# A cross-attention and RWKV kernel: the search for the softmax shift over 128 keys in four rounds instead of 32 keys in one

## The chip, the cores and the metric

The kernel runs on one core of a Trainium2 chip. The metric is the device time of one execution in microseconds. A core has five engines with queues of their own: TensorE (PE, matrix products; its weight loads are listed as PEld), VectorE (DVE), ScalarE (ACT), GpSimd (POOL) and SyncE (SP, which here issues DMAs). Each engine works off its instructions in order and waits on semaphores that others raise. TensorE's results go to PSUM, 8 banks of 512 float32 numbers in each of 128 partitions.

## What is computed

There are 8 batch elements of 256 tokens and 256 channels, each with a context of 1,601 tokens.

```python
# L0: grouped-query cross-attention, 32 query heads, 8 key/value heads, head size 8
q = x @ Wq + bq;  k = ctx @ Wk + bk;  v = ctx @ Wv + bv
scores = einsum('bkgld,bksd->bkgls', q, k) / sqrt(8) + mask     # mask is 0 here
attn = softmax(scores, axis=-1)
x = layernorm(attn_times_v @ Wo + bo + x) * gamma + beta
# L1: an RWKV block on x: layernorm, token-shift mixing with tanh, projections r, k, v, g, w,
# a recurrence over 256 tokens (s = k v^T + w * s; out = r (u * k v^T + s)), group norm,
# output product, then a channel-mixing feed-forward
```

The softmax subtracts a shift from each row of scores ahead of the exponential. The kernel takes as shift the largest of a few of the row's scores, plus 45. Any shift that neither overflows nor underflows gives the same result.

## The kernel before, in words

The 32 heads of an element are worked in four groups, and the 1,601 keys in 13 chunks of 128, so an element has 52 steps. `score_tile` computes two tiles of scores a step (each two matmuls of 512 columns that use different rows of the array), `exp_tile` on ScalarE turns each into exponentials (128x1024 numbers), and `weigh` multiplies them by v (8 matmuls of 512 columns in the trace for a step). Score tile n waits until the exponential of tile n-2 has read its PSUM banks.

`all_turns` runs ten turns of these 52 steps. In turn `it`, element `b` has its scores, while the other elements are at other stages beside it: `f` has keys and queries projected, `a` is prepared, `c` is in the RWKV block, `d` in the feed-forward. On TensorE, `score_rows` and `side` place this other work between the steps, at step numbers that are written out by hand; DVE, GpSimd and SyncE have their own hand-written order. The order of the instructions on each engine is fixed by the program, and no scheduler moves them. A step in `LIGHT` has its weighing split between score tiles; in other steps two steps' weighing stands in one block.

The part around the change is the search for the shift. It is done twice per element, once for each half `g` of the key/value heads, since a half has its own stacks `k_stack[g]` and `q_stack[g]` (parts of k and q in bf16, loaded by `load_stacks`). Half 1 of element `b` is searched in its own turn at step 10 (`B_ROUND`); this text calls it the early place. Half 0 of element `a` is searched a turn ahead at step 33 (`A_ROUND`), the late place. For element 0, half 0 is searched ahead of all turns (`first_projection`), the start. In `sub_round` (line 735) TensorE multiplies 32 pairs of a 128-row block of queries and the first 32 keys, all into banks 6 and 7. In `reduce_round` (line 1153) DVE takes the largest of every 32 numbers, bank by bank. Then:

- `negate_shift` (DVE) writes -(max + 45), `turn_shift` (TensorE, line 761) transposes it into bank 6, `split_shift` (DVE, line 1186) splits it into three bf16 parts, and SyncE writes them to DRAM (`shift_to_dram`) and into three rows of `q_stack` (`shift_to_stack`). Score tiles of that half wait for this.
- `keep_output` (DVE, line 1201) copies a finished group of weighed sums out of PSUM; the next group's first weighing waits for it.
- `see_mask` (DVE) reduces the mask. `token_differences` and `shift_mix` (DVE) prepare the mixing of element `c`, for which TensorE waits at step 12; `state_pass` (DVE) is one of 8 passes of the recurrence; `spread_v` (SyncE) broadcasts v for it; `bias_kv` (DVE) takes projected keys and values of `f` out of PSUM.

A second copy of the program (`general`) exists for inputs with a mask or an underflow; it does not run here. All matrix products have one helper and so one line, L710, in the trace.

## Time and profile before

| | |
|---|---|
| median of 3 runs | 1222.68 us |
| lowest, highest | 1221.52, 1224.78 us |
| the profiled execution: time | 1224.78 us |
| the profiled execution: span, first to last instruction | 1223.0 us |
| mean granted clock of TensorE | 0.943 |
| PE busy | 85% |
| ACT busy | 71% |
| DVE busy | 46% |
| POOL busy | 25% |

The busy shares are means over stages with different limits. The chain that ended last is by engine 45% PE, 17% ACT, 16% issue, 10% DVE, 5% DMA and 4% POOL. "Idle before" in a row is the time for which the engine stood still ahead of that instruction, with the engine that ended the wait. The granted clock is given in tenths or as a mean, 1.00 being TensorE's full 2.4 GHz.

### The profile page before, as it was taken

The page shows a single profiled execution, that of the slowest core. Times are in us where ns is not written, and L with a number is a line of the kernel's source. Part 1 is how long each engine was busy: PE and PEld are TensorE (multiplying, and loading weights), DVE is VectorE, ACT ScalarE, POOL GpSimd, SP SyncE. Part 2 cuts the span into 40 slices and gives each one's busy share as a digit, 9 for nine tenths or more (in the row PEclk, how much of TensorE's full clock was granted, in tenths as well). Part 3 has the DMA queues.
Part 4 walks back from the last instruction along what each step waited for, and adds up shares of the span by engine and source line. Part 5 has one row for each costly group of instructions (what it writes and reads, how often), then busy time and mean ns, then how long its engine had stood idle before and what let it go on. Part 6 is the DMA issues. An engine that isn't in the chain of part 4 may idle for free.

```text
span 1223.0 us, 18095 instructions
## 1 busy us (share of the span) xinstructions
PE 1039.0 (85%) x7100; PEld 367.6 (30%) x7100; DVE 567.0 (46%) x1081; ACT 868.8 (71%) x953; POOL 304.8 (25%) x349
## 2 busy tenths in 40 slices
PE   3068998899999999999999999999998899886664
PEld 1012222332334233333333233323332233223312
DVE  5313112474355544474347435554446343835463
ACT  1148988579877888779787877788777888884010
POOL 6204105140232305230514023220514011401130
PEclk9579999899999999999999999999999999999766
DMA  5643314271227133541436122803342022200310
GB/s 174 165 115 106 95 56 81 51 145 56 43 77 144 24 80 92 70 98 56 81 63 141 56 47 73 153 15 84 88 67 40 2 49 36 47 1 9 47 23 11
DMA packets 65565, 87.47 MB, mean 72 GB/s; under 512 B 8208, under 2 KB 48192, under 8 KB 65472
## 3 DMA queue, kind: packets, MB, share of 16 engines
q1 hardware_dynamic: 63536, 82.91, 31.6%
q0 software_dynamic: 1936, 3.32, 1.0%
q8 instruction: 58, 0.95, 0.3%
q14 instruction: 35, 0.29, 0.1%
HBM read 50.74 MB, written 18.62 MB: 57 GB/s over the span
## 4 chain that ended last, share of the span: by engine, by line
PE 45%; ACT 17%; issue 16%; DVE 10%; DMA 5%; POOL 4%; SPq 3%; POOLq 0%; DVEq 0%; ACTq 0%
PE psum L710 44%; ACT probs L649 14%; DMA vs<-v_c 4%; SPq L371 2%; DVE vs L1277 1%; DVE k_stack L1480 1%; POOL vs L553 1%; POOL xm L536 1%; ACT L649 1%; ACT L686 1%; DVE vs L1270 1%; SPq L330 1%; DVE xa L1244 1%; DMA q_stack<-q_stacked 1%; DVE row_max L1156 0%
## 5 line engine op out<-in xcount | busy, mean ns | idle before, releaser
L649 ACT ACTIVATE probs<-psum 128x1024 f32<-128x1024 f32 (+1 forms) x832 | 799.4, 1022 | 225.2 <-PE psum L710 224.0
L710 PE MATMUL psum<-probs,v_aug 128*9 128x512 f32 (+1 forms) x3328 | 425.7, 611 | 1.3 <-DVE o_raw L1204 1.2
L710 PE MATMUL psum<-q_stack,k_stack 64*128 64x512 bf16 (+1 forms) x1664 | 291.3, 390 | 56.5 <-ACT probs L649 44.5
L710 PEld LDWEIGHTS psum<-q_stack,k_stack 64*128 64x128 bf16 (+1 forms) x1664 | 72.6, 95 | 431.0 <-ACT probs L649 357.2
L1277 DVE TENSOR_TENSOR_SCAN vs<-w_c,vs 128x514 f32<-128x514 f32 x64 | 102.7, 1604 | 21.9 <-POOL vs L544 20.0
L710 PEld LDWEIGHTS psum<-probs,v_aug 128*9 128x9 f32 (+1 forms) x3328 | 62.3, 90 | 166.6 <-issue 155.8
L553 POOL TENSOR_TENSOR vs<-r_c,vs 128x512 f32<-128x512 f32 x64 | 86.6, 1366 | 97.3 <-DVE tmp L1411 59.6
L536 POOL TENSOR_TENSOR xm<-tmp,xa 128x512 f32<-128x512 f32 x40 | 45.6, 1156 | 202.3 <-DVE tmp L1264 202.3
L523 POOL TENSOR_TENSOR rstd<-moments,eps 128x2 f32<-128x2 f32 x24 | 4.7, 194 | 296.9 <-DVE moments L1230 296.9
L1204 DVE COPY o_raw<-psum 128x512 f32<-128x512 f32 x32 | 22.0, 687 | 91.5 <-PE psum L710 91.5
L1264 DVE SCALAR_TENSOR_TENSOR tmp<-psum,chan,sx 128x256 f32<-128x256 f32 x80 | 33.5, 478 | 54.1 <-PE psum L710 54.1
L710 PE MATMUL psum<-ctx_t,w_kv 128*128 128x400 f32 (+1 forms) x128 | 50.0, 527 | 6.8 <-DVE attn L1218 6.0
L1270 DVE TENSOR_TENSOR vs<-k_c,vs 128x512 f32<-128x512 f32 x64 | 50.4, 788 | 0.3
L488 POOL COPY v_aug<-v_st 128x384 f32<-128x384 f32 x16 | 8.1, 504 | 161.1 <-PE psum L710 158.8
L1133 DVE TENSOR_SCALAR kv<-psum,b_kv 128x400 f32<-128x400 f32 (+1 forms) x28 | 17.7, 631 | 46.3 <-PE psum L710 46.3
L1156 DVE TENSOR_REDUCE row_max<-psum 128x16 f32<-128x512 f32 x32 | 20.6, 685 | 36.7 <-PE psum L710 36.7
L710 PE MATMUL psum<-k_stack,q_stack 48*128 48x32 bf16 x512 | 9.0, 174 | 31.1 <-DMA q_stack<-q_stacked 29.2
L710 PEld LDWEIGHTS psum<-ctx_t,w_kv 128*128 128x128 f32 x128 | 23.3, 195 | 27.8 <-DVE attn L1218 8.5
L1454 DVE RECIPROCAL xm<-xm 128x512 f32<-128x512 f32 x8 | 26.8, 3347 | 7.1 <-ACT xm L686 7.1
L1150 DVE TENSOR_REDUCE mask_max<-ctx_t 128x1 f32<-128x1601 f32 x16 | 28.7, 1805 | 0.0
L1244 DVE TENSOR_SCALAR xa<-psum,chan 128x256 f32<-128x256 f32 x32 | 15.9, 540 | 21.2 <-PE psum L806 21.2
L1124 DVE TENSOR_SCALAR q<-psum,chan 128x256 f32<-128x256 f32 x16 | 7.0, 480 | 40.0 <-PE psum L710 24.4
(175 smaller groups left out, 1058.5 us busy)
## 6 DMA issues: line engine op xcount, KB each, us to landing
vs<-v_c SPq DMA_DIRECT2D x64, 257.0 KB, 7.6
ctx_t<-in_mask SPq DMA_DIRECT2D x8, 1601.0 KB, 6.5
k_stacked<-k_parts SPq DMA_DIRECT2D x48, 200.1 KB
k_stack<-k_stacked SPq DMA_DIRECT2D x32, 300.2 KB, 6.7
ctx_t<-in_ctx_t SPq DMA_DIRECT2D x24, 400.0 KB, 6.2
q_stacked<-q_parts SPq DMA_DIRECT2D x96, 64.0 KB, 2.0
q_stack<-q_stacked SPq DMA_DIRECT2D x32, 192.0 KB, 7.2
ctx_t<-in_ctx_t SPq DMA_DIRECT2D x8, 401.0 KB, 6.3
```

Of the source, the lines that this page charges most:

```text
L371: sp.dma_start(vs[:, j, :, :].rearrange("p e l -> p (e l)"), src.broadcast_to([16, HD, EC * (L + 1)]))\
L536: nc.gpsimd.tensor_tensor(xm[MIX_ORDER[n]][:, :, :], tmp[n % 2][:, :, :], xa[:, :, 1:L + 1], ALU.add)\
L553: nc.gpsimd.tensor_tensor(vs[:, j, :, 0:L], r_c[:, :, :], vs[:, j, :, 0:L], ALU.mult)\
L649: nc.scalar.activation(probs[turn_step % NP][t][0:w, :, :], ps[t][0:w, :, :], ACT.Exp).then_inc(exped.sem, 1)
L710: return nc.tensor.matmul(dst, lhsT, rhs, start=start, stop=stop)
L1150: nc.vector.tensor_reduce(mask_max[:, a, lc:lc + 1], ctx_t[:, lc, :], AX.X, ALU.max, apply_absolute_value=True).then_inc(mask_seen.sem, 1)
L1204: nc.vector.tensor_copy(o_raw[:, :], po).then_inc(o_kept.sem, 1)
L1244: last = nc.vector.tensor_scalar(xa[:, e, 1:L + 1], halves(at)[:, e, :], vec(w, e), vec(bias, e), ALU.mult, ALU.add)
L1264: last = nc.vector.scalar_tensor_tensor(tmp[n % 2][:, e, :], halves(at)[:, e, :], vec(f"s{f}", e), sx[:, e, :], ALU.add, ALU.mult)
L1270: nc.vector.tensor_tensor(vs[:, j, :, 1:L + 1], k_c[:, :, :], vs[:, j, :, 1:L + 1], ALU.mult)\
L1277: nc.vector.tensor_tensor_scan(flat, w_c[:, :, :].rearrange("p e l -> p (e l)"), flat, 0.0, ALU.mult, ALU.add)\
L1454: link(nc.vector.reciprocal(std_o[:, :, :], std_o[:, :, :]))
```

## The change

The search now looks at the first 128 keys instead of the first 32. The 128 numbers of a product fill a bank four times faster, so the search goes in four rounds: round r multiplies 8 pairs of a query block and 128 keys (4 into each of banks 6 and 7), and DVE reduces both banks in one instruction of 1,024 numbers. Round r on TensorE waits until DVE has reduced round r-1. At the early place the rounds stand at steps 9 to 12, at the late place at 31 to 34. The shift of the early place is transposed at step 14 instead of 12 and stored at step 16 instead of 14. On DVE the four reductions stand between other work, and at the early place `split_shift` moves behind `keep_output`.

```diff
-A_ROUND, B_ROUND = 33, 10
-FIRST_KEYS = 32
+A_ROUNDS = [31, 32, 33, 34]
+B_ROUNDS = [9, 10, 11, 12]
...
-        sub_scored = [sig(f"sub_scored{g}") for g in range(GQ)]
-        sub_reduced = [sig(f"sub_reduced{g}") for g in range(GQ)]
+        sub_scored = [sig(f"sub_scored{g}", 4) for g in range(GQ)]
+        sub_reduced = [sig(f"sub_reduced{g}", 4) for g in range(GQ)]
...
-                        if step == 14 and b is not None:
+                        if step == 16 and b is not None:
                             shift_to_dram(b, 1)
                             shift_to_stack(b, 1)
...
-            def sub_round(n, g):
-
+            def sub_round(n, g, r):
+
+                t, pair = r // 2, r % 2
                 pe.wait_ge(stack_in[g].sem, stack_in[g].at(n))
-                for u in range(16):
-                    t, pair, hd, lc = u // 8, u // 4 % 2, u // LC % 2, u % LC
+                pe.wait_ge(sub_reduced[g].sem, sub_reduced[g].at(n, r))
+                for u in range(4):
+                    hd, lc = u // LC, u % LC
                     for half in range(2):
                         p0 = HALF * half
-                        last = mm(psum[:, 6 + half, FIRST_KEYS * u:FIRST_KEYS * u + FIRST_KEYS],
+                        last = mm(psum[:, 6 + half, P * u:P * u + P],
                                   q_stack[g][p0:p0 + DOT, t, 2 * pair + hd, P * lc:P * lc + P],
-                                  k_stack[g][p0:p0 + DOT, t, 0:FIRST_KEYS])
+                                  k_stack[g][p0:p0 + DOT, t, 0:P])
                 last.then_inc(sub_scored[g].sem, 1)
...
-                    if step == 12:
+                    if step == 14:
                         turn_shift(b, 1)
...
-            def reduce_round(n, g):
-                dve.wait_ge(sub_scored[g].sem, sub_scored[g].at(n))
-                for half in range(2):
-                    last = nc.vector.tensor_reduce(row_max[:, :].rearrange("p (r a u) -> p r a u", a=2, u=4)[:, :, half, :],
-                                                   bank(6 + half).rearrange("p (r u k) -> p r u k", u=4, k=FIRST_KEYS),
-                                                   AX.X, ALU.max)
-                last.then_inc(sub_reduced[g].sem, 1)
+            def reduce_round(n, g, r):
+                dve.wait_ge(sub_scored[g].sem, sub_scored[g].at(n, r + 1))
+                nc.vector.tensor_reduce(row_max[:, 8 * r:8 * r + 8],
+                                        psum[:, 6:8, :].rearrange("p a (u k) -> p (a u) k", k=P), AX.X, ALU.max)\
+                  .then_inc(sub_reduced[g].sem, 1)
...
                     if b is not None:
-                        reduce_step(b, 1, general)
-                        negate_shift(b, 1)
+                        reduce_step(b, 1, 0, general)
+                        reduce_step(b, 1, 1, general)
                     if c is not None:
                         dve.wait_ge(xt_turned.sem, xt_turned.at(c))
                         token_differences(c, 1, 5, "ln1_w", "ln1_b")
+                    if b is not None:
+                        reduce_step(b, 1, 2, general)
                     if c is not None:
                         shift_mix(mix, "maa_x", mix_ready)
                     if b is not None:
-                        split_shift(b, 1)
+                        reduce_step(b, 1, 3, general)
+                        negate_shift(b, 1)
                     if it > lo and a is not None and not general:
                         see_mask(a, 1)
                     if b is not None:
                         keep_output(b, 0)
+                        split_shift(b, 1)
...
+                    if a is not None:
+                        reduce_step(a, 0, 0, general)
                     if c is not None:
                         state_pass(c, 7)
+                    if a is not None:
+                        reduce_step(a, 0, 1, general)
                     if f is not None:
                         bias_kv(f, 1, KV_BANK[1])
                     if a is not None:
-                        reduce_step(a, 0, general)
+                        reduce_step(a, 0, 2, general)
+                        reduce_step(a, 0, 3, general)
                         negate_shift(a, 0)
```

TensorE at the early place of a middle element, before. Matmuls named `k_stack,q_stack` are the search, `q_stack,k_stack` are score tiles, `probs,v_aug` is the weighing, `mix,w` the mixing product, `ident,neg_shift` the transpose of the shift:

```order
L710 MATMUL psum<-q_stack,k_stack 128x512 x2
L710 MATMUL psum<-k_stack,q_stack 128x32 x32
L806 MATMUL psum<-ident,xn 128x128 x4
L710 MATMUL psum<-q_stack,k_stack 65x512 x4
L710 MATMUL psum<-probs,v_aug 9x512 x8
L710 MATMUL psum<-q_stack,k_stack 128x512 x4
L710 MATMUL psum<-mix,w 128x256 x2
L710 MATMUL psum<-mix,w 32x256 x2
L710 MATMUL psum<-ident,neg_shift 32x128
```

TensorE at the same place, changed, from the first round on:

```order
L710 MATMUL psum<-k_stack,q_stack 128x128 x8
L710 MATMUL psum<-q_stack,k_stack 128x512 x2
L710 MATMUL psum<-probs,v_aug 9x512 x4
L710 MATMUL psum<-q_stack,k_stack 128x512 x2
L710 MATMUL psum<-k_stack,q_stack 128x128 x8
L808 MATMUL psum<-ident,xn 128x128 x4
L710 MATMUL psum<-q_stack,k_stack 65x512 x4
L710 MATMUL psum<-k_stack,q_stack 128x128 x8
L710 MATMUL psum<-probs,v_aug 9x512 x8
L710 MATMUL psum<-q_stack,k_stack 128x512 x4
L710 MATMUL psum<-k_stack,q_stack 128x128 x8
L710 MATMUL psum<-mix,w 128x256 x2
```

One block of 32 matmuls has become four blocks of 8, the first one step earlier, the last between a pair of score tiles and the mixing product.

DVE at the early place, changed (before, both reductions stood directly behind `xn`, and `shift_parts` directly behind `mix`). `xa`, `sx` are the token differences, `mask_max` the mask, `o_raw` the kept output, `shift_parts` the split shift:

```order
L1242 TENSOR_SCALAR xn<-x,moments,rstd 128x256 x2
L1162 TENSOR_REDUCE row_max<-psum 128x8 x2
L1249 TENSOR_SCALAR xa<-psum,chan 128x256 x2
L1252 COPY xa<-first_rows 128x2
L1254 TENSOR_TENSOR sx<-xa 128x512
L1162 TENSOR_REDUCE row_max<-psum 128x8
L1258 SCALAR_TENSOR_TENSOR mix<-sx,chan,xa 128x256 x2
L1162 TENSOR_REDUCE row_max<-psum 128x8
L1188 TENSOR_SCALAR neg_shift<-row_max 128x32
L1157 TENSOR_REDUCE mask_max<-ctx_t 128x1
L1209 COPY o_raw<-psum 128x512
L1198 CAST shift_parts<-psum 32x128
```

The third reduction stands ahead of `mix`, and the kept output ahead of the split shift.

TensorE at the late place, changed (`ctx_t,w_kv` is the projection of keys and values, `vs,heads` the gathering of the recurrence):

```order
L710 MATMUL psum<-k_stack,q_stack 128x128 x8
L710 MATMUL psum<-probs,v_aug 9x512 x8
L710 MATMUL psum<-q_stack,k_stack 128x512 x4
L710 MATMUL psum<-k_stack,q_stack 128x128 x8
L710 MATMUL psum<-ctx_t,w_kv 128x400 x2
L710 MATMUL psum<-q_stack,k_stack 128x512 x4
L710 MATMUL psum<-k_stack,q_stack 128x128 x8
L710 MATMUL psum<-probs,v_aug 9x512 x8
L710 MATMUL psum<-q_stack,k_stack 128x512 x4
L710 MATMUL psum<-k_stack,q_stack 128x128 x8
L710 MATMUL psum<-vs,heads 32x512 x4
```

Before, one block of 32 stood where the third block of 8 stands now. On DVE at the late place, the first reduction stands ahead of the last state pass, the second behind it, and the other two behind the second `bias_kv`:

```order
L1140 TENSOR_SCALAR kv<-psum,b_kv 128x401
L1162 TENSOR_REDUCE row_max<-psum 128x8
L1275 TENSOR_TENSOR vs<-k_c,vs 128x2x256
L1282 SCALAR_TENSOR_TENSOR vs<-w_c,vs 128x514
L1162 TENSOR_REDUCE row_max<-psum 128x8
L1140 TENSOR_SCALAR kv<-psum,b_kv 128x400
L1162 TENSOR_REDUCE row_max<-psum 128x8 x2
```

The state pass (`vs`) now lies between two reductions that TensorE waits for.

## Rows read from the trace of the kernel before

**Rows 1.** The page, part 1: busy us, share of the span, instructions.
```profile
PE 1039.0 (85%) x7100; PEld 367.6 (30%) x7100; DVE 567.0 (46%) x1081; ACT 868.8 (71%) x953; POOL 304.8 (25%) x349
```

**Rows 2.** Windows: two elements, then the stretch of a lower clock.
```profile
core 0: us, PE busy (x) PEld busy (x) DVE busy (x) ACT busy (x) POOL busy (x), PEclk, DMA share, GB/s
...
320.60:453.30 132.70, 125.23 (x888) 44.84 (x888) 67.76 (x133) 107.73 (x119) 36.02 (x36) 0.99 0.37 79
453.30:584.40 131.10, 123.63 (x888) 44.75 (x889) 67.75 (x133) 107.77 (x119) 36.07 (x36) 1.00 0.38 80
...
333.00:336.40 3.40, 2.88 (x24) 1.23 (x28) 1.62 (x2) 2.63 (x3) 3.26 (x4) 0.80 0.03 6
```

**Rows 3.** Timeline, late place: start us, us, engine, line, operation, idle before.
```profile
405.25 0.68 DVE L1270 TENSOR_TENSOR vs<-k_c,vs 128x512 f32<-128x512 f32 x1
405.97 1.23 DVE L1277 TENSOR_TENSOR_SCAN vs<-w_c,vs 128x514 f32<-128x514 f32 x1
...
406.34 0.61 PE L710 MATMUL psum<-q_stack,k_stack 64*128 64x512 bf16 x4
406.83 1.94 ACT L649 ACTIVATE probs<-psum 128x1024 f32<-128x1024 f32 x2 [1.43 <-PE psum L710]
...
407.11 0.61 DVE L1133 TENSOR_SCALAR kv<-psum,b_kv 128x401 f32<-128x401 f32 x1
...
407.64 1.38 DVE L1270 TENSOR_TENSOR vs<-k_c,vs 128x512 f32<-128x512 f32 x1
...
409.20 1.94 ACT L649 ACTIVATE probs<-psum 128x1024 f32<-128x1024 f32 x2 [0.43 <-PE psum L710]
```

**Rows 4.** Lines by shape: searching matmuls and two kinds of DVE reduction.
```profile
L1150 DVE TENSOR_REDUCE mask_max<-ctx_t 128x1 f32<-128x1601 f32 x16 | 28.7, 1805 | 0.0
...
L1156 DVE TENSOR_REDUCE row_max<-psum 128x16 f32<-128x512 f32 x32 | 20.6, 685 | 36.7 <-PE psum L710 36.7
...
L710 PE MATMUL psum<-k_stack,q_stack 48*128 48x32 bf16 x512 | 9.0, 174 | 31.1 <-DMA q_stack<-q_stacked 29.2 <-DVE v_st L1146 1.9
```

**Rows 5.** Timeline, early place, PE and DVE.
```profile
351.00 0.10 PEld L710 LDWEIGHTS psum<-q_stack,k_stack 64*128 64x128 bf16 x2 [0.44 <-ACT probs L649]
...
352.30 0.39 PE L710 MATMUL psum<-q_stack,k_stack 64*128 64x512 bf16 x2
352.31 0.67 PEld L710 LDWEIGHTS psum<-k_stack,q_stack 48*128 48x128 bf16 x32
...
353.02 0.66 PE L806 MATMUL psum<-ident,xn 128*128 128x128 f32 x4
...
354.54 0.99 DVE L1244 TENSOR_SCALAR xa<-psum,chan 128x256 f32<-128x256 f32 x2
...
357.31 2.11 PE L710 MATMUL psum<-mix,w 128*128 128x256 f32 x8 [0.71 <-DVE mix L1253]
...
359.57 0.60 PE L710 MATMUL psum<-q_stack,k_stack 64*128 64x512 bf16 x4
```

**Rows 6.** Timeline, SP queue after the early place.
```profile
363.24 1.52 SPq L356 DMA_DIRECT2D q_stack<-shift_stacked  x2
...
370.27 3.27 SPq L371 DMA_DIRECT2D vs<-v_c  x3
```

**Rows 7.** Timeline, start of the first element.
```profile
61.54 0.61 PE L710 MATMUL psum<-k_stack,q_stack 48*128 48x32 bf16 x32 [29.20 <-DMA q_stack<-q_stacked]
62.19 1.29 DVE L1156 TENSOR_REDUCE row_max<-psum 128x16 f32<-128x512 f32 x2 [19.53 <-PE psum L710]
...
70.66 1.03 PE L710 MATMUL psum<-q_stack,k_stack 64*128 64x512 bf16 x4 [6.28 <-issue]
```

**Rows 8.** Timeline, first element's loop, early place.
```profile
98.14 3.53 DVE L1150 TENSOR_REDUCE mask_max<-ctx_t 128x1 f32<-128x1601 f32 x2
...
109.34 1.55 PE L710 MATMUL psum<-probs,v_aug 128*9 128x512 f32 x8 [1.20 <-DVE o_raw L1204]
```

**Rows 9.** Timeline, DVE, last late place.
```profile
936.91 2.09 DVE L1277 TENSOR_TENSOR_SCAN vs<-w_c,vs 128x514 f32<-128x514 f32 x1
```

58 lines of the change are left out of this document (32 added, 26 removed).

## The prediction, made before the changed kernel ran

> **What bounds the kernel now.** I read the page's busy shares first [rows 1]. TensorE (PE) is busy 85% of the span, ScalarE (ACT) 71%, VectorE (DVE) 46%. No engine is full, so the share of PE is not yet the bound. I then cut the span by element: from one loading of the second key stack to the next it is 132.70 us and 131.10 us [rows 2], and in those PE is busy about 124 us and ACT 108 us. The sharper view is the timeline [rows 3]. ACT takes 1.94 us for the two exponentials of a step. PE must issue two score tiles between them. Where 16 weighing matmuls (1.90 us) lie between two pairs of score tiles, ACT is idle for 0.43 us, and where more lies there, it is idle for longer: 1.43 us ahead of 406.83. So the main loop is a ring of PE and ACT. Anything that PE does or waits for between two pairs of score tiles delays ACT almost in full, and anything that PE does while it would wait for ACT costs nothing. DVE has spare time, but every wait of PE for DVE enters the ring. The question is therefore not how much DVE work is added, but where PE now waits for it.
>
> **The change part by part.** There are 16 maxima searches: one at the start with nothing beside it (start), one in the first element's loop at each of two places, and then seven times the early place (group half 1, old step 10) and six times the late place (group half 0, old step 33). Each had 32 matmuls of 32 columns and two reductions of 512 numbers. Each now has four rounds of 8 matmuls of 128 columns and one reduction of 1,024, and round r of PE waits until DVE has reduced round r-1.
>
> *Price of a round on PE.* Two score matmuls of 512 columns take 0.39 us and four take 0.61 us [rows 3], so one further pair is 0.22 us. A pair of a quarter of the columns is 0.055 us, and four pairs are 0.22 us. The weight loads do not hold it: 32 of them took 0.67 us [rows 5], 0.021 us each, 0.042 us a pair. I take 0.25 us a round, 1.0 us for four. The old block took 0.50 us: from the score pair at 352.30 to the next block at 353.02 is 0.72 us [rows 5], less the pair's 0.22. Bounds: 0.22 us a round below; above, 0.70 us, if the pairs did not overlap at all (4 x 174 ns, the mean of one old matmul [rows 4]). I stand near the lower end because both rows of overlapping matmuls do.
>
> The Trainium skill ("TensorE: Matmul & The Clock Gate", section "Back-to-back issue gap") gives about 81 ns for each weight load and matmul in a sustained stream at 128 columns. By that a round would be an estimated 8 x 81 = 0.65 us instead of 0.25. The old stream, with 32 columns but the same weights, ran at about 0.021 us each [rows 5], and no row here has 128 columns in bf16.
>
> *Price of a reduction.* 512 numbers take 0.685 us and 1,601 take 1.805 us [rows 4]. The slope is 1.12 / 1,089 = 1.03 ns a number, so 1,024 take 0.685 + 0.527 = 1.21 us, and four 4.85 us against 1.3 us. DVE gets 3.5 us more work at each of 16 places, 57 us in all. Only what PE waits for counts. Bounds: 1.21 us, and 1.37 us (twice the row of 512).
>
> *Start.* PE, DVE, PE, DVE alternate with nothing beside them. Old: 61.54 to 63.48, 1.94 us [rows 7]. PE's clock is at the half level there: four score matmuls take 1.03 us and two 0.61, a pair 0.42, so a round is 0.42 plus about 0.19 until the last lands, 0.6. With 1.21 for the reduction and 0.05 to hand over, a round is 1.87 us and four are 7.5 us. **+5.5 us**, all of it on the path (the shift's DMAs, then the first score tile at 70.66, follow in one chain). Bounds 4.5 (full clock, 0.39 a round) and 6.5 (0.7 and 1.4 a round).
>
> *Early place, in an element with everything running* [rows 5]. Round 0 stands after the score tile at 350.5; PE waits 0.44 us for ACT there, which covers it. DVE is free for its reduction after xn, at 351.25, done by 352.5. Round 1 stands where the old block was, can start at 352.55, and is over at 352.8, 0.2 us earlier than the old block. Its reduction ends at 354.2. Round 2 comes after the score tiles at 353.4 and so waits: it runs 354.25 to 354.5, and the weighing starts 0.4 us later than at 354.15. On DVE the token differences (1.8 us, 354.54 to 356.34) now start at 354.2, the third reduction follows at 356.05 and ends at 357.3. Round 3 runs then, and the mix, which was ready at 357.25, is ready at 358.2. PE starts the mix product 0.94 us later than at 357.31. The shift's transpose (0.4 to 0.5 us) no longer follows it, so the score tiles of 359.57 come 0.4 us later. At its new place, ahead of the product with h_a, PE waits for ACT's tanh of the same step, which hides most of it. I take **+0.5 us** for each of 7. Bounds: -0.2 (only round 1 counts) and +1.3 (the whole delay of the mix, and the shift's transpose not hidden).
>
> What is queued behind: split_shift now follows keep_output. It would end near 364.5 instead of 361.05. The queue of SP then needs 3.7 us (from 361.05 to 364.76, the end of the second shift issue), until 368.2, and the spread of v starts at 370.27 [rows 6]. So the spread is not pushed, with 2 us to spare. Past that, each us is a us, since the spread stands in the chain of waits.
>
> *Late place* [rows 3, 9]. Rounds 0 and 1 stand in PE's dense stretch and cost 0.25 each. DVE: bias_kv ends at 407.72; first reduction to 408.95; then the state pass, whose multiply was slow (1.38 us) beside a GpSimd multiply that is over by then, so 0.68 + 1.23 as at 405.25: to 410.9; second reduction to 412.1. Round 2 is ready on PE at 411.75 and waits 0.45 us. Round 3 (at 415) finds its reduction done. Sum: 4 x 0.25 + 0.45 - 0.50 = 0.95. A little of it is taken where PE waits for ACT ahead of step 34's second tile: **+0.9 us** for each of 6. Bounds: 0 (all hidden) and 2.3 (a state pass of 1.38 + 2.09 us, slow rows [rows 3, 9], so the wait is near 1.9). The last of the six has no key projection between round 1 and round 2 and that scan of 2.09 us; I add 0.4 for it.
>
> *First element's loop* [rows 8]. Two mask reductions hold DVE until 101.67. Round 0 is done before. Round 1 must wait for reduction 0, until 102.95, where the old block began right after the score tile of step 11, before the mask reductions were over: about +1.8 at ACT. But now keep_output precedes split_shift, and the wait of 1.20 us at 109.34 for o_raw goes. Net +0.9. Late place: DVE is free, rounds cost their 1.0 - 0.5 and part hides under ACT: +0.3.
>
> Sum: 5.5 + 0.9 + 0.3 + 7 x 0.5 + 6 x 0.9 + 0.4 = **16.0 us**. The profiled execution took 1224.8 us (span 1223.0), so it would be 1240.8. The median of the three runs is 2.1 us below it, which gives **1239 us** as time.
>
> **The rivals.**
> 1. *The rounds do not overlap.* At 0.70 us a round, 0.45 more: start +1.8, late 6 x 1.8 = 10.8, early about 1 each, 7. Together 19.6 more, 1258 us. For it: weights change with each matmul. Against: the old block's 0.021 us a load. The rule quoted above would lead here.
> 2. *DVE becomes the bound at the late place.* If the state pass takes 3.5 us, by those slow rows, PE waits 1.9 us at round 2; 6 x 1.4 = 8.4 more, 1247 us. For it: such rows are there [rows 3, 9]. Against: they stand beside a GpSimd multiply.
> 3. *The clock takes it back: not slower.* In the elements of 132.7 us the granted clock was 0.80 over 3.4 us (333.0 to 336.4), full before it [rows 2]; the element of 131.10 us had 1.00 throughout. Such a dip costs 1.6 us. The trace has nine such stretches between 213 and 1091. If the shifted work kept the clock up in eight, 12.8 us of the 16.0 go and the time is 1226, no change; only with all nine and the places hidden as well would it be faster, about 1218. For it: the rounds fill gaps of PE. Against: the dips lie in the steps before the rounds, which the change does not touch.
> 4. *The clock falls more often.* PE waits at both places; with one more dip of 1.6 us at each of 13, 20.8 more, 1260 us. Against: PE already waited 0.71 us for the mix [rows 5], in elements whose early place has the full clock.
>
> **How the numbers follow.** Forecast 0.58, rival 1 0.10, rival 2 0.15, rival 3 0.09, rival 4 0.08. The bounds give 4.5 + 0 + 0 - 1.4 + 0 = 3 us at the least and 6.5 + 2 + 1 + 9 + 14 = 33 at the most; not all come together, so by the bounds alone I take +7 to +28, 1230 to 1251. That leaves out rivals 1, 3 and 4, 0.27. I reach down to 1226, which takes in rival 3 short of a gain, and up to 1254, which takes in rival 4 where only half or so of the places dip; about 0.2 stays outside. A change under 0.3% (3.7 us) can't be told from none. Slower: 0.58 + 0.10 + 0.15 + 0.08 = 0.91. Of rival 3, 0.06 is the same and 0.03 faster.
>
> **What would show it.** Eight matmuls of 128 columns in about 0.25 us (first to last issue), the reduction at 1.21 us, the first score tile at about 76 us instead of 70.66, early-place idle of PE behind DVE of about 0.4 and 0.5 us, late-place idle of 0.45 us ahead of round 2 only, elements of 132 to 134 us, and the spread of v still released by v_c. An element no longer than before would say that the ring has slack that I don't see. A start of less than 4 us more, or rounds over 0.5 us, would make the sum wrong.

## The result, and the profile after

The changed kernel takes 1242.80 us (median of 4 runs, 1239.51 to 1243.42) against 1222.10 us for the kernel before in the same job. The ratio is 1.0174, 95% interval 1.0157 to 1.0191: 20.7 us slower. The profiled execution took 1244.15 us, its span is 1242.3 us, 19.3 us more than before, at a mean granted clock of 0.942 (0.943 before). So the mean clock is the same, and the loss is not a lower one. Fifteen further executions of the changed kernel took 1240.76 to 1245.78 us; one took 1389.71 us at a mean granted clock of 0.732 and is compared with nothing here.

The page's busy line, the two elements that answer to [rows 2], and the shapes that answer to [rows 4]:

```profile
PE 1050.1 (85%) x7100; PEld 374.4 (30%) x7100; DVE 615.0 (50%) x1113; ACT 870.0 (70%) x953; POOL 305.6 (25%) x349
...
329.60:463.50 133.90, 126.70 (x889) 46.02 (x887) 73.81 (x137) 107.76 (x118) 36.27 (x36) 0.99 0.36 78
463.50:597.30 133.80, 125.18 (x889) 45.39 (x887) 73.72 (x137) 107.97 (x118) 36.27 (x36) 1.00 0.36 78
...
L1162 DVE TENSOR_REDUCE row_max<-psum 128x8 f32<-128x1024 f32 x64 | 78.0, 1219 | 46.3 <-PE psum L710 45.8
L710 PE MATMUL psum<-k_stack,q_stack 48*128 48x128 bf16 x512 | 26.8, 225 | 48.2 <-DMA q_stack<-q_stacked 29.5 <-DVE row_max L1162 12.3 <-DVE v_st L1153 3.9
L649 ACT ACTIVATE probs<-psum 128x1024 f32<-128x1024 f32 x768 | 738.5, 1022 | 225.1 <-PE psum L710 224.2
```

DVE has 48 us more work, PE 11 us more, ACT the same with more idle time ahead of its exponentials (224.2 us instead of 205.2 in the same row of before). A reduction of 1,024 is 1.22 us. The search's matmuls waited 12.3 us for the reductions in all. And the two elements are equally long, 133.90 and 133.80 us, where those of before differed by 1.6: the stretch of the half clock is there in the first (clock 0.99) and absent from the second (1.00), and the second has gained nothing by that.

To place the loss I took, for each of the 52 steps of each turn, the start of its first exponential in both profiles, and what their difference grows by between two steps. Turns are counted from 0; the early place lies between steps 8 and 18, the late one between 30 and 38.

| where | forecast, us | growth in the profile, us |
|---|---|---|
| start (first exponential 71.30, now 77.00) | 5.5 | 5.7 |
| turn 0, early and late | 1.2 | 0.77 + 0.39 |
| early place, turns 1 to 7 | 7 x 0.5 = 3.5 | -0.74, 0.61, 2.12, 1.88, 2.31, 0.73, 0.61: 7.5 |
| late place, turns 1 to 6 | 5.8 | 5 x 0.62, then 2.92: 6.0 |
| elsewhere | 0 | -1.62 ahead of step 8, +1.05 behind step 38 |
| sum | 16.0 | 19.8 |

Outside the two places the growth of a turn is at most 0.06 us, except where the two profiles have stretches of the half clock (a "low stretch", 3.4 us or a multiple of it, at a granted clock of 0.50) in different places. These differences are what stands under "elsewhere". At steps 4 and 5 of turns 4 and 5 the kernel before had a low stretch and this one has none (-1.57, -1.64); in turn 7 it is the other way (+1.65). Behind step 38 of turn 6 the low stretch of this kernel lasts 6.8 us and that of before 3.4 (+0.97).

The -0.74 of turn 1 can't be compared with the other turns. The kernel before has two low stretches there, of 6.8 and 3.4 us, and the changed one a single one of 3.4. In both, TensorE also waits at this place for DVE's `v_st`, 1.87 us before and 3.89 us now, since it asks a step earlier.

**Start.** It answers to [rows 7]:

```profile
61.27 0.61 PE L710 MATMUL psum<-k_stack,q_stack 48*128 48x128 bf16 x8 [29.51 <-DMA q_stack<-q_stacked]
61.92 1.23 DVE L1162 TENSOR_REDUCE row_max<-psum 128x8 f32<-128x1024 f32 x1 [19.85 <-PE psum L710]
63.29 0.61 PE L710 MATMUL psum<-k_stack,q_stack 48*128 48x128 bf16 x8 [1.41 <-DVE row_max L1162]
...
76.35 1.04 PE L710 MATMUL psum<-q_stack,k_stack 64*128 64x512 bf16 x4 [6.24 <-issue]
```

A round is 2.02 us (61.27 to 63.29): 0.65 until DVE can start, 1.23 for the reduction, 0.14 to hand over. Nothing lies beside it. The forecast had 1.87 us (0.6, 1.21 and 0.05), so four rounds are 0.6 us longer than that. This start began 0.27 us earlier than that of before (61.27 against 61.54), and the first exponential is 5.7 us late.

**Early place, turn 2**, a turn with the half clock at its steps 4 and 5, ahead of this place, as in the forecast's rows [rows 5]. The place itself has the full clock:

```profile
357.35 0.39 PE L710 MATMUL psum<-k_stack,q_stack 48*128 48x128 bf16 x8
357.66 0.39 PE L710 MATMUL psum<-q_stack,k_stack 64*128 64x512 bf16 x2
...
359.18 0.39 PE L710 MATMUL psum<-k_stack,q_stack 48*128 48x128 bf16 x8
...
360.98 0.40 PE L710 MATMUL psum<-k_stack,q_stack 48*128 48x128 bf16 x8
...
363.95 0.40 PE L710 MATMUL psum<-k_stack,q_stack 48*128 48x128 bf16 x8 [0.19 <-DVE row_max L1162]
364.64 2.11 PE L710 MATMUL psum<-mix,w 128*128 128x256 f32 x8 [0.29 <-DVE mix L1258]
```

Eight matmuls hold PE for 0.31 us (357.35 to 357.66). Rounds 0 to 2 show no wait in these rows, and the mixing product waits 0.29 us where it waited 0.71. The whole place costs 0.61.

**Early place, turn 3**, with the full clock throughout:

```profile
489.63 0.69 DVE L1306 SCALAR_TENSOR_TENSOR xm<-xm,psum 128x512 f32<-128x512 f32 x1
...
490.38 0.40 PE L710 MATMUL psum<-k_stack,q_stack 48*128 48x128 bf16 x8 [0.57 <-DVE xm L1306]
...
492.98 0.40 PE L710 MATMUL psum<-k_stack,q_stack 48*128 48x128 bf16 x8 [0.68 <-DVE row_max L1162]
...
494.40 1.93 ACT L649 ACTIVATE probs<-psum 65x1024 f32<-65x1024 f32 x2 [1.04 <-PE psum L710]
...
494.78 0.40 PE L710 MATMUL psum<-k_stack,q_stack 48*128 48x128 bf16 x8 [0.27 <-DVE row_max L1162]
...
497.75 0.40 PE L710 MATMUL psum<-k_stack,q_stack 48*128 48x128 bf16 x8 [0.19 <-DVE row_max L1162]
498.44 2.11 PE L710 MATMUL psum<-mix,w 128*128 128x256 f32 x8 [0.29 <-DVE mix L1258]
```

The same instructions, but now round 0 waits for `xm` (the feed-forward's output of element `d`, which frees bank 6), and rounds 1 and 2 wait too: 0.57 + 0.68 + 0.27 = 1.52 us, what this place costs beyond that of turn 2 (2.12 - 0.61 = 1.51).

**Late place**, turn 2, as [rows 3]:

```profile
416.73 1.23 DVE L1282 TENSOR_TENSOR_SCAN vs<-w_c,vs 128x514 f32<-128x514 f32 x1
417.88 1.20 DVE L1162 TENSOR_REDUCE row_max<-psum 128x8 f32<-128x1024 f32 x1
...
419.19 0.26 PEld L710 LDWEIGHTS psum<-k_stack,q_stack 48*128 48x128 bf16 x8 [0.44 <-issue]
419.22 0.40 PE L710 MATMUL psum<-k_stack,q_stack 48*128 48x128 bf16 x8
419.25 1.94 ACT L649 ACTIVATE probs<-psum 128x1024 f32<-128x1024 f32 x2 [0.64 <-PE psum L710]
...
421.83 0.39 PE L710 MATMUL psum<-k_stack,q_stack 48*128 48x128 bf16 x8
```

The second reduction ends at 419.08 and round 2 follows at 419.22: it waited, as forecast, some 0.4 us. This is inferred: the weight load's idle time before it is 0.44, and the row names no releaser, but the load follows the end of the reduction by 0.11 us. The other rounds don't wait. The multiply ahead of the scan was the fast one, 0.68 us.

**The shift's way out.** SP's queue, which answers to [rows 6]:

```profile
372.86 1.52 SPq L356 DMA_DIRECT2D q_stack<-shift_stacked  x2
377.53 3.29 SPq L371 DMA_DIRECT2D vs<-v_c  x3
```

The store ends at 374.38, 3.15 us ahead of the spread of v. It was not pushed.

### The profile page after: what moved, and what is told of

It reads as the page before. It is cut to its first block, busy times and chain, and to the rows that moved or that the text cites. A ratio compares the mean times of both kernels' runs of the same rounds, so it can differ in the third digit from the quotient of the medians.

```text
span 1242.3 us, 18191 instructions
## 1 busy us (share of the span) xinstructions
PE 1050.1 (85%) x7100; PEld 374.4 (30%) x7100; DVE 615.0 (50%) x1113; ACT 870.0 (70%) x953; POOL 305.6 (25%) x349
## 4 chain that ended last, share of the span: by engine, by line
PE 35%; issue 20%; DVE 14%; ACT 13%; POOL 8%; DMA 6%; SPq 3%; POOLq 0%; DVEq 0%; ACTq 0%
PE psum L710 35%; ACT probs L649 10%; DMA vs<-v_c 5%; DVE row_max L1162 3%; DVE vs L1282 2%; SPq L371 2%; POOL k_rest L501 1%; POOL k_parts L505 1%; DVE vs L1275 1%; POOL xm L536 1%; DVE k_stack L1495 1%; POOL vs L553 1%; ACT L649 1%; ACT L686 1%; DVE xa L1249 1%
## 5 line engine op out<-in xcount | busy, mean ns | idle before, releaser
L1162 DVE TENSOR_REDUCE row_max<-psum 128x8 f32<-128x1024 f32 x64 | 78.0, 1219 | 46.3 <-PE psum L710 45.8
L710 PE MATMUL psum<-k_stack,q_stack 48*128 48x128 bf16 x512 | 26.8, 225 | 48.2 <-DMA q_stack<-q_stacked 29.5
L1275 DVE TENSOR_TENSOR vs<-k_c,vs 128x512 f32<-128x512 f32 x64 | 47.0, 735 | 0.3
L710 PEld LDWEIGHTS psum<-k_stack,q_stack 48*128 48x128 bf16 x512 | 18.4, 97 | 65.9 <-issue 54.7
```

The costliest lines, as they stand in the source:

```text
L710: return nc.tensor.matmul(dst, lhsT, rhs, start=start, stop=stop)
L1162: nc.vector.tensor_reduce(row_max[:, 8 * r:8 * r + 8], psum[:, 6:8, :].rearrange("p a (u k) -> p (a u) k", k=P), AX.X, ALU.max)\
L1275: nc.vector.tensor_tensor(vs[:, j, :, 1:L + 1], k_c[:, :, :], vs[:, j, :, 1:L + 1], ALU.mult)\
```

## The experiments

Twelve more kernels ran. Each is compared with the kernel before in its own job (medians 1221.18 to 1222.86 us). "Growth" is the growth of the table above, always against the kernel before. The profile of the kernel before is of its slowest execution (1224.78 us), so growths in a turn say more than their sum.

| kernel | median, us (range, runs) | ratio, 95% |
|---|---|---|
| start_one | 1238.38 (1236.06 to 1239.32, 4) | 1.0136, 1.0117 to 1.0155 |
| early_old | 1235.51 (1232.74 to 1236.37, 4) | 1.0121, 1.0104 to 1.0138 |
| late_old | 1239.11 (1237.09 to 1242.22, 4) | 1.0154, 1.0130 to 1.0179 |
| short_reduce | 1226.59 (1222.93 to 1228.01, 7) | 1.0037, 1.0022 to 1.0053 |
| move_only | 1218.47 (1217.29 to 1221.26, 11) | 0.9974, 0.9962 to 0.9987 |
| round3_late | 1243.15 (1239.40 to 1245.45, 4) | 1.0178, 1.0152 to 1.0205 |
| start_banks | 1241.47 (1237.17 to 1242.54, 4) | 1.0156, 1.0131 to 1.0180 |
| write_first | 1235.51 (1233.26 to 1244.63, 4) | 1.0102, 1.0077 to 1.0127 |
| cheap128 | 1236.00 (1233.37 to 1242.09, 4) | 1.0105, 1.0078 to 1.0132 |
| root_first | 1243.31 (1242.59 to 1245.55, 5) | 1.0179, 1.0154 to 1.0204 |
| best128 | 1235.33 (1230.26 to 1235.98, 6) | 1.0100, 1.0075 to 1.0125 |
| early32 | 1216.95 (1209.81 to 1219.30, 12) | 0.9951, 0.9932 to 0.9969 |

### One part undone at a time

**start_one**: the start searches 32 keys in one block.

```diff
-                    for r in range(4):
-                        sub_round(a, 0, r)
+                    sub_once(a, 0)
```

> The changed kernel, but the search at the start is again one block of 32 keys (one round, two reductions); early and late place stay in four rounds. Theory (serial start): the 5.7 us by which the first exponential came later (77.00 against 71.30 us) are all on the path and nothing later absorbs them, so this kernel takes 1242.8 - 5.7 = 1237.1 us, and the first exponential is back at 71.3 us. Rival (absorbed later): the loop has slack behind the start, for instance in waits for DMA loads of the next element, and the time falls by under 2 us, to about 1241 us.

Measured: the first exponential is at 71.75 (77.00 changed, 71.30 before); both places cost about what they do in the changed kernel (the early place 2.41 and 2.47 us in the two full-clock turns 3 and 4, 0.61 to 0.77 in turns 2, 5, 6 and 7). The time falls by 4.4 us, against 5.3 at the first exponential; executions of one kernel differ by more than this gap of 0.9. The start's term stands.

**early_old**: the early place as before, with the order of split and transpose as before too.

```diff
-                        sub_round(b, 1, r)
+                        if r == 1:
+                            sub_once(b, 1)
...
-                    if step == 14:
+                    if step == 12:
                         turn_shift(b, 1)
```

> The changed kernel, but with the early place as it was before (one block of 32 keys at step 10, the shift turned at step 12 and stored at step 14, the split ahead of keep_output). Theory (the early place costs what DVE makes PE wait): in the changed kernel's turn 3, where the clock is full in both traces, the exponentials fall back 2.1 us between steps 11 and 16; in turn 2, where the clock is low at steps 4 and 5 in both, 0.5 us. Six of the seven turns lose 2.0 us unless a low clock hid it. Undone, the time falls by 7 to 12 us, to 1231 to 1236 us, and each turn without a low clock is 2.0 us shorter. Rival (my forecast's 0.5 us a turn): it falls by 3.5 us, to 1239 us, and the rest of the loss is the clock's.

Measured: growth at the early place 0.00 in turns 2 to 7, late place unchanged at 0.62, 1.26 in turn 6 (this profile has no low stretch there), 7.3 us less in time. The early place costs twice its forecast of 3.5 us.

**late_old**: the late place as before.

```diff
-                            sub_round(a, 0, r)
+                            if r == 2:
+                                sub_once(a, 0)
```

> The changed kernel, but with the late place as it was before (one block of 32 keys at step 33). Theory: in turns 2 to 5 the late place costs 0.6 to 0.7 us, in turn 6, which has no key projection between the rounds, 1.3 us and a low clock on top. Undone, the time falls by about 5 us, to 1238 us. Rival (my forecast): 0.9 us each in five turns and 1.3 in one, 5.8 us, to 1237 us; the two differ in the turns, not in the sum. A second rival (the round's wait brings the clock down at step 34 of turn 6): the low clock there goes too, and turn 6 is 2.9 us shorter.

Measured: growth at the late place 0.00, and 3.7 us less in time. In this profile all of turns 2 to 6 had the low clock at their steps 4 and 5, and each early place cost 0.61 to 0.77. That pointed to the pattern of the result: the place is cheap where PE comes late to it. Turn 7 had the full clock and cost 0.61 too; the part on the prediction returns to it. The low stretch at step 34 of turn 6 is gone, as the second rival said, and the late place there costs 2.9 us less. But early_old keeps the four rounds and has no low stretch there either, so the round's wait alone does not bring it.

### DVE's reductions or PE's matmuls

**short_reduce**: DVE reduces 32 of each 128 columns, PE multiplies as in the change. This takes the maximum over 32 keys only.

```diff
-                                        psum[:, 6:8, :].rearrange("p a (u k) -> p (a u) k", k=P), AX.X, ALU.max)\
+                                        psum[:, 6:8, :].rearrange("p a (u k) -> p (a u) k", k=P)[:, :, 0:32], AX.X, ALU.max)\
```

> The changed kernel, but DVE reduces only the first 32 of the 128 columns of each product, 256 numbers a round instead of 1,024 (the matmuls stay at 128 columns; the shift is the maximum over 32 keys as before). A reduction then takes about 0.42 us instead of 1.22. Theory (PE's waits for DVE are the loss): the start is shorter by 4 x 0.8 = 3.2 us, the early place by 1 to 1.5 us in each of six turns, the late place by 0 to 0.3 us; together 9 to 12 us less, 1231 to 1234 us. Rival (PE's own rounds are the loss, 64 matmul blocks of 0.25 to 0.3 us): only the start gets shorter, 1239.6 us.

```profile
L1162 DVE TENSOR_REDUCE row_max<-psum 128x8 f32<-128x256 f32 x64 | 26.9, 420 | 56.8 <-PE psum L710 55.9
L710 PE MATMUL psum<-k_stack,q_stack 48*128 48x128 bf16 x512 | 26.4, 224 | 38.1 <-DMA q_stack<-q_stacked 29.8 <-DVE v_st L1153 3.5 <-DVE row_max L1162 2.9
```

Measured: 16.2 of the 20.7 us go, more than the 9 to 12 expected. A reduction takes 0.42 instead of 1.22 us, and PE's waits for it are 2.9 us instead of 12.3. PE's matmuls are the same, and what they cost by themselves is what is left at the late place: 0.31 us. The early place costs 0.16, 0.42 and 0.35 us in the full-clock turns 2 to 4. The loss is in the waits for reductions.

### The move without the four rounds

**move_only**: the kernel before, with the shift transposed at step 14, stored at 16, and its split behind `keep_output`.

```diff
-                    if step == 12:
+                    if step == 14:
                         turn_shift(b, 1)
...
-                        split_shift(b, 1)
...
                         keep_output(b, 0)
+                        split_shift(b, 1)
```

> The kernel before with one part of the change alone: at the early place the shift is transposed at step 14 instead of 12 and stored at step 16, and DVE splits it behind keep_output; the search stays one block of 32 keys. Theory (the move is a gain inside the change): the transpose leaves the stretch between the mixing product and the score tiles of step 14 and stands where PE waits for ScalarE's tanh, and in turn 0 the wait of 1.20 us for o_raw goes. With short reductions the four-round kernel gained 0.4 us at the early place in turns 5 to 7 and 1.5 us in turn 0. So here 0.4 to 0.5 us a turn and 1.5 us in turn 0, 4 to 5 us less than before, about 1217 us. Rival (hidden anyway): the transpose only changes places with a wait of the same length, and only turn 0 gains, 1220 us.

```profile
107.55 0.69 DVE L1204 COPY o_raw<-psum 128x512 f32<-128x512 f32 x1 [4.10 <-PE psum L710]
108.25 0.41 PE L710 MATMUL psum<-ident,neg_shift 128*32 128x128 f32 x2
108.39 1.13 PE L710 MATMUL psum<-probs,v_aug 128*9 128x512 f32 x8
```

The weighing in the last row is the one that waited 1.20 us for `o_raw` [rows 8]; it no longer waits, and turn 0 is 2.65 us shorter. Only 1.20 us of this is that wait. The kernel before had a low stretch from 109.7 to 113.1 us and this profile has none there; two weighing blocks that took 1.55 and 1.89 us in it take 1.13 and 1.05, another 1.3 us. In turns 2 to 7 the move gives 0.07 us each, and not the 0.4 to 0.5 of the transpose: the transpose was hidden there all along. The move alone is faster than the kernel before by 0.13 to 0.38%. How much of that is the move and how much a clock that fell less often, no run here separates.

### What makes the early place dear in some turns

**round3_late**: round 3 one step later, the mix ahead of the third reduction.

```diff
-B_ROUNDS = [9, 10, 11, 12]
+B_ROUNDS = [9, 10, 11, 13]
...
-                    if b is not None:
-                        reduce_step(b, 1, 2, general)
                     if c is not None:
                         shift_mix(mix, "maa_x", mix_ready)
                     if b is not None:
+                        reduce_step(b, 1, 2, general)
                         reduce_step(b, 1, 3, general)
```

> The changed kernel, but at the early place the fourth round stands at step 13 instead of 12, and DVE does the mix ahead of the third reduction. Theory (the mix is what is late): in a turn with full clock the mixing product started 1.1 us late behind the third reduction and 0.25 us behind the fourth round; with both out of its way the early place costs 1.0 us instead of 2.1 us in such turns, and about 0.2 us instead of 0.6 us in turns with a low clock at steps 4 and 5. Together 5 us less, 1238 us. Rival (the waits at rounds 0 to 2 are the loss): the mix had waited for the product in any case, the early place costs 1.8 us or more, and the time stays above 1241 us.

DVE, and TensorE's first weighing of the next group, in turn 3:

```profile
503.24 1.22 DVE L1162 TENSOR_REDUCE row_max<-psum 128x8 f32<-128x1024 f32 x1 [2.01 <-PE psum L710]
...
506.32 0.68 DVE L1209 COPY o_raw<-psum 128x512 f32<-128x512 f32 x1
...
507.14 1.04 PE L710 MATMUL psum<-probs,v_aug 128*9 128x512 f32 x8 [0.51 <-ACT probs L649]
```

Measured: no gain (1243.15). The mixing product comes 1.0 us earlier, but the last reduction ends late, the mask's (1.81 us) follows it, and the kept output is done only at 507.00; the weighing behind it starts at 507.14 after a wait of 0.51 us (put down to ACT, which had long been done). 0.7 us is given back. In the turns 4 and 5 with the full clock the place costs 2.61 and 2.19, where 1.0 was expected; in turns 2, 3 and 6, with a low stretch ahead of the place, it costs 0.24 to 0.56, and -0.34 in turn 7. So the mix was not what is late in turns 4 and 5; my theory at that point fell.

**start_banks**: the start's rounds go to three pairs of banks, so that three of them need no reduction first.

```diff
-                        sub_round(a, 0, r)
+                        sub_round(a, 0, r, START_BANKS[r], max(r - 2, 0))
```

> The changed kernel, but at the start the four rounds use four different times of free PSUM: banks 6 and 7, 0 and 1, 2 and 3, and 6 and 7 again, so only the fourth round waits, for the first reduction. Theory (hand-over between PE and DVE is 0.8 us of each 2.02 us): DVE then reduces without a gap, 4 x 1.23 = 4.9 us after the first round's 0.65, and the first exponential comes 3 x 0.8 = 2.4 us earlier, at 74.6 us instead of 77.0; the time is 1240.4 us. Rival (DMA sets the start): the first exponential stays at 77 us.

Measured: the first exponential at 74.75, 2.25 us earlier, as four reductions in a row (4.62 us) are the chain then. The turns from 2 on are as in the changed kernel but for the low stretches.

**write_first**: `write_out` (which computes `xm`) stands ahead of the layer norm's row moments, and reduction 0 ahead of `xn`.

```diff
-                    if c is not None:
-                        row_moments(x0, c, 1)
                     if d is not None:
                         write_out(d)
+                    if c is not None:
+                        row_moments(x0, c, 1)
...
+                    if b is not None:
+                        reduce_step(b, 1, 0, general)
                     if c is not None:
                         scaled_rows(xn, x0, c, 1).then_inc(xn_ready.sem, 1)
                     if b is not None:
-                        reduce_step(b, 1, 0, general)
                         reduce_step(b, 1, 1, general)
```

> The changed kernel with two moves on DVE at the early place: the feed-forward's output is formed ahead of the row moments of the second layernorm instead of behind them, and the first reduction stands ahead of xn instead of behind it, in the time that GpSimd needs for the root. Theory (in turns with full clock TensorE waits for DVE at rounds 0 and 1): round 0 then waits for nothing and round 1 for at most 0.2 us, where they waited 0.57 and 0.68 us; the early place costs 1.0 to 1.3 us instead of 2.1 in turns with full clock, stays at 0.6 in turns with a low clock at steps 4 and 5, and turns are no longer all of one length. About 4 us less than the changed kernel, 1239 us, or 1.5 us less if most turns draw the low clock. Rival (the loss is DVE's 3.5 us of additional work, wherever it stands): DVE is late by the same amount at the mix, and the full-clock turns still lose 2.0 us; 1242.8 us.

Turn 5, full clock:

```profile
757.18 0.40 PE L710 MATMUL psum<-k_stack,q_stack 48*128 48x128 bf16 x8
...
758.84 1.23 DVE L1162 TENSOR_REDUCE row_max<-psum 128x8 f32<-128x1024 f32 x1
759.98 0.73 DVE L1242 TENSOR_SCALAR xn<-x,moments,rstd 128x256 f32<-128x256 f32 x2
760.21 0.40 PE L710 MATMUL psum<-k_stack,q_stack 48*128 48x128 bf16 x8 [1.05 <-DVE row_max L1162]
```

Round 0's wait is gone, and round 1 waits 1.05 us instead of 0.68: the place costs 1.84 where it cost 2.31. The wait moved. DVE works without a gap from 753.76 to the mix at 765.6. It is not one instruction that is late; all of DVE's work ahead of the mix is. The median is 7.3 us below the changed kernel's, more than the growths in the profile explain (this profile is of the slowest of the four runs, 1244.63 us at a clock of 0.941; the others took 1233.26 to 1237.61 at 0.947 to 0.954, and the changed kernel's four had 0.944 to 0.946), so I put no number on the gain.

**cheap128**: write_first and start_banks together.

> The moves of the kernel just before, and at the start four rounds in three pairs of free banks. Theory: the two gains add, since one lies ahead of all turns and the other inside turns: the first exponential at 74.7 us, and 6 us less than the changed kernel, 1237 us; the search over 128 keys then still costs 15 us against the kernel before. Rival (they share a wait): no gain over the better of the two alone, 1239 us.

Measured: 1236.00 us, no better than write_first alone, though its first exponential is at 75.13 instead of 77.65. The executions behind the two medians spread over 9 and 11 us, so 2.5 us can't be seen in four runs.

**root_first**: on GpSimd, the root of the layer norm's variance stands ahead of the last subtraction of the key split. In the changed kernel DVE idles 4.58 us for this root in turn 5 and is then busy to the mix, with one gap of 0.58 us.

```diff
                 pool.wait_ge(k_r1.sem, k_r1.at(a))
                 nc.gpsimd.tensor_copy(k_parts[:, 1, :], k_rest[:, :]).then_inc(k_mid.sem, 1)
+                if c is not None:
+                    root(c, 0)
                 pool.wait_ge(k_mid.sem, k_mid.at(a))
...
-                        split_k(a)
-                    if c is not None:
+                        split_k(a, c)
+                    elif c is not None:
                         root(c, 0)
```

> The changed kernel, with one thing moved on GpSimd: the reciprocal root of the layer norm's variance (0.19 + 0.70 us, rstd) stands ahead of the last subtraction of the key split (3.0 us, k_parts) instead of behind it. In the changed kernel's turn 5, which has the full clock, DVE stands idle 4.58 us for that root, up to 753.45, and is then busy with almost no gap until the mix is ready at 765.96: scaling, v_st, row moments, write_out, xn, four reductions' worth of work. Theory A (DVE is the bound of the early place in turns with the full clock, and its run begins where GpSimd's root arrives): the root comes 3.0 us earlier, DVE is held next by the transposes of v on TensorE, near 754.0, so 1.7 us earlier than now; xm is ready ahead of round 0, whose wait of 0.6 to 0.8 us goes, and round 1's of 0.68 too. The early place then costs what it does in turns with the low clock: 0.6 to 1.1 us instead of 1.9 to 2.3, in each turn with the full clock (three in the profile of the changed kernel), nothing in the others; 1238 to 1240 us. Rival B (the rounds' own chain of PE, DVE, PE is the bound, wherever DVE's run begins): the waits only move to rounds 2 and 3 and the early place still costs 1.7 or more there; 1242 us, no change. Rival C (the later key split pushes the DMAs that load the key stack): slower by a few us.

```profile
749.44 0.70 POOL L528 TENSOR_TENSOR rstd<-rstd,minus_half 128x2 f32<-128x2 f32 x1
750.12 3.02 POOL L507 TENSOR_TENSOR k_parts<-k_rest,k_parts 64x1601 bf16<-64x1601 f32 x1
...
L1245 DVE TENSOR_SCALAR x<-x,moments,rstd x2: 402/1716/3031, 750.3 to 753.2; 128x256 f32<-128x256 f32 x2
...
753.64 0.69 DVE L1364 TENSOR_TENSOR x<-x,rows 128x512 f32<-128x512 f32 x1
```

The third row is the summary of one line's instructions (min, median, max in ns, first and last start in us). Measured: 1243.31 us, near the time of rival B, but by none of the three mechanisms. The root is there at 750.14 instead of 753.34 (the turn starts 0.6 us earlier too), and DVE starts at 750.25. But of its two instructions on `x` one took 3.03 us and the other 0.40 (before the move both took 0.41). The long one began just after GpSimd's subtraction and ended just after it, near 753.2. DVE is where it was without the move, since the same subtraction holds it, once by the queue and once by the instruction beside it. The Trainium skill ("SBUF — State Buffer", section "SBUF: two separate sides") says that VectorE, in a two-port mode or with two inputs in SBUF against a GpSimd instruction that reads SBUF, and GpSimd share one pair of ports under an exclusive lock, that whoever starts first has it for the whole instruction, and that the other blocks fully. The length agrees with that rule: 0.41 us became 3.03 beside an instruction of 3.02. Which mode the instruction ran in, no run here shows. Not every DVE instruction is held: in the changed kernel the layer norm's statistics (two instructions, 0.75 us, from 747.84) ran beside a GpSimd cast (1.51 us, from 747.80) and took 0.74 us elsewhere without it.

The early place costs about what it did in the full-clock turns 3 to 5 (1.89, 1.81 and 2.28 us). In turns 2 and 6, with the half clock at steps 4 and 5, it costs 1.51 us where it cost 0.61 and 0.73: PE reaches round 0 of turn 2 at 356.34 instead of 357.35, DVE is ready only 0.1 us earlier, and PE waits 0.68 and 0.27 us at rounds 1 and 2. So a low stretch ahead of the place does not make it cheap by itself.

**best128**: that move together with those of cheap128.

> The same move on GpSimd, with write_out ahead of the row moments, reduction 0 ahead of xn, and the four rounds of the start spread over three pairs of banks. Expected from the parts: start +4 instead of +5.7 over the kernel before, early place 0.3 to 0.7 in every turn, late place 0.62; 3.4 + 7 x 0.5 + 7 x 0.65 + 1 = 13 us over the kernel before, less where a turn has the low clock at a place at which TensorE would wait anyway: 1231 to 1236. If it is no better than the kernel with those moves and without the one on GpSimd (1236), the root was not what held DVE.

Measured: 1235.33 us, within my 1231 to 1236, and no better than cheap128 (1236.00), which I had named as the sign that the root did not hold DVE. The time was met without its parts: the early place was to cost 0.3 to 0.7 us in every turn. In the full-clock turns 3 to 5 it costs 1.45, 0.93 and 1.29 us (cheap128 1.81 and 2.12 in its turns 4 and 5), in turns 2 and 6, with the half clock ahead of the place, 0.87 and 0.86 (cheap128 0.66 in such turns), and the last late place costs 2.89 with a low stretch. In turn 5 round 1 waits 0.51 us, and DVE is busy without a gap from 743.54 to beyond the mix.

**early32**: the kernel before with the moves of move_only, and the search of 32 keys one step earlier.

```diff
-A_ROUND, B_ROUND = 33, 10
+A_ROUND, B_ROUND = 33, 9
```

> The kernel before with the 32 keys in one round, with the shift's transpose, store and split moved as in the change, and the whole search of the early place one step earlier (step 9 instead of 10). In the kernel before, DVE stands idle 2.0 us for the search's products (to 616.83) and then runs without a gap to the mix, for which TensorE waits 0.71 us. Theory: the chain search, reduction, token differences, mix decides that wait; the products are there 1.6 us earlier, DVE fills its idle time with the reduction, the next thing that it waits for is the transpose of xn (617.4), so the mix comes 0.7 to 0.9 us earlier, and the wait of 0.71 goes, in turns of either clock: 7 x 0.5 to 0.7, so 1213.5 to 1215 us against 1218.5 with the moves alone. Rival: the 0.71 us are filled by another wait in the same place, such as the end of a transfer or of an exponential, and the time is that of the moves alone, 1218 us. Second rival: PE gives back the time where its clock falls more often; 1220 us.

First the kernel before in turn 4, then early32:

```profile
616.83 1.29 DVE L1156 TENSOR_REDUCE row_max<-psum 128x16 f32<-128x512 f32 x2 [2.03 <-PE psum L710]
...
621.01 2.11 PE L710 MATMUL psum<-mix,w 128*128 128x256 f32 x8 [0.71 <-DVE mix L1253]
```

```profile
607.01 1.29 DVE L1156 TENSOR_REDUCE row_max<-psum 128x16 f32<-128x512 f32 x2
...
609.11 0.99 DVE L1244 TENSOR_SCALAR xa<-psum,chan 128x256 f32<-128x256 f32 x2 [0.60 <-PE psum L806]
...
612.31 2.11 PE L710 MATMUL psum<-mix,w 128*128 128x256 f32 x8
```

Measured: 1216.95 us, 0.49% faster than before (0.31 to 0.68%), the best kernel here. DVE's idle time of 2.03 us takes the reduction, the next thing that it waits for is the transpose of `xn`, and PE's wait of 0.71 is gone. In the turns 3, 4, 6 and 7, whose clock is that of before, the growth is -0.49, -0.79, -0.78 and -0.77. In turns 2 and 5 the low clock at steps 4 and 5 is absent, which gives 1.64 us, and the place gives -0.13 and +0.17. The median is 1.5 us below move_only's, of the 3.5 to 5 expected; the two intervals overlap, so how much of it is real is not settled.

## Why the prediction was right, and where it was not

The time (1242.8 us against 1239 forecast, range 1226 to 1254) and the sign came out. Step by step:

- **The ring of PE and ACT, and waits of PE for DVE as the price.** Right: short_reduce takes DVE's time alone away, and 16.2 of 20.7 us go.
- **Price of a reduction.** 1.21 us forecast, 1.22 measured.
- **Price of a round on PE.** 0.25 us forecast, 0.31 measured (357.35 to 357.66). Rival 1 (0.70 us) falls, and its condition with it: matmuls with new weights do overlap here. The Trainium skill's rule that the prediction quoted ("TensorE: Matmul & The Clock Gate", section "Back-to-back issue gap", an estimated 0.65 us a round) does not fit this stream: 0.31 us for eight is 0.039 us each. The kernel's pairs use different rows of the array; that this is the reason was not tested by itself.
- **Start.** 5.5 forecast, 5.7 measured; start_one confirms it. A round was 0.15 us longer than forecast, and the earlier begin hid part of that.
- **Turn 0.** 1.2 forecast, 1.16 measured. The exchange of waits happened as described: PE waits 1.90 us at round 1 (1.8 forecast), and the wait of 1.20 us for `o_raw` is gone, as in move_only. That the sum agrees hangs on the clock: both profiles have one low stretch in this place, and in start_banks, root_first and best128, which have none, it costs -0.73.
- **The move of the transpose.** I let it give back 0.4 to 0.5 us at each early place. move_only gives 0.07. In the forecast for turn 2 this was made good by rounds 1 and 2, which don't delay the weighing by the 0.4 us that I took. So the 0.61 beside my 0.5 is in part two errors that cancel.
- **Early place: this step failed.** "I take +0.5 us for each of 7" stood for turns of both kinds and was read in one, turn 2 [rows 5]. Measured in turns 2 to 7: 0.61 to 0.73 in the three with the half clock at steps 4 and 5, and 1.88 to 2.31 in the three without, beyond my upper bound of 1.3. The trace of before had the full-clock turn as well [rows 2], and rival 3 used it for the clock alone. DVE ahead of its old reduction, in turns 2, 3 and 7 of before:

```profile
353.13 1.29 DVE L1156 TENSOR_REDUCE row_max<-psum 128x16 f32<-128x512 f32 x2 [1.88 <-PE psum L710]
...
484.19 1.29 DVE L1156 TENSOR_REDUCE row_max<-psum 128x16 f32<-128x512 f32 x2 [0.45 <-PE psum L710]
...
1012.09 1.29 DVE L1156 TENSOR_REDUCE row_max<-psum 128x16 f32<-128x512 f32 x2 [4.06 <-PE psum L710]
```

  It had 1.88 us to spare in turn 2 (1.84 to 2.03 in turns 4 to 6, which had a low stretch too) and 0.45 in turn 3. Three reductions of 1.22 ahead of the mix instead of two that took 1.29 together add 2.4 us to DVE. Where PE came late, DVE had most of that time; where PE was on time, it had not. Turn 7 separates this from the clock. No further element is prepared in it, DVE had 4.06 us to spare at the full clock, and in late_old, start_one and root_first, which have the full clock at its steps 4 and 5, the place costs 0.61 to 0.62 us there. What decides is the time that DVE has to spare when PE arrives. The term came out at 7.5 us instead of 3.5. write_first, in which DVE runs without a gap and PE's waits only move, bears this out (best128 made them shorter in the full-clock turns, but not 0.3 to 0.7); root_first was to decide it and could not in its full-clock turns, where DVE stayed as late as before; in its turns 2 and 6 the place grew dear when PE came earlier.
- **Late place.** 0.9 forecast, 0.62 measured, in each of turns 1 to 5; the wait at round 2 is there, and about 0.3 more hides under ACT than I took. The last of the six costs 1.26 to 1.27 in five of the experiments (forecast 1.3) and 2.92 in the changed kernel, where 16 weighing matmuls took 3.16 us in a low stretch (granted 0.50 from 955.1 to 958.5 us; the window below holds only its first part). In start_one, root_first and best128 a low stretch lies there too, and the place costs 2.88 to 2.91. The changed kernel:

```profile
952.90:956.30 3.40, 2.46 (x22) 0.76 (x26) 2.41 (x3) 1.93 (x3) 1.77 (x3) 0.82 0.00 0
...
954.23 0.40 PE L710 MATMUL psum<-k_stack,q_stack 48*128 48x128 bf16 x8 [0.79 <-DVE row_max L1162]
954.56 3.16 PE L710 MATMUL psum<-probs,v_aug 128*9 128x512 f32 x16
```

- **SP's queue.** The spread of v was not pushed, as forecast.
- **Rival 2** fell: the state pass was the fast one, even in turn 6, where its multiply took 0.78 us and round 2 waited 0.79. **Rival 3** fell in an odd way. (Its window, 333.0 to 336.4, held only the first part of the stretch, hence 0.80; the clock was at 0.50 from 335.0 to 338.4.) Low stretches did vanish, in turns 4 and 5, but nothing came back: the early place cost 1.3 to 1.7 us more there. **Rival 4**: the clock fell more often in turns 6 and 7 and less often in turns 4 and 5; the mean is 0.942 against 0.943. A new low stretch did come at one place where PE waits, the last late one, in four of the ten kernels with four rounds there; rival 4 had a new one at all 13 places.

So the growth was 3.8 us more than forecast: the early places came out 4.0 us dearer (turn 1 with its -0.74 among them), the late ones 1.4 cheaper (4.4 without the clock, against 5.8), and the clock, with 1.66 us at the last late place and -0.57 elsewhere, did nearly all of the rest. The range held, but the nearness of 1243 to 1239 us owes something to luck: a term that was half its size stood beside one that was too large.
